# Two layers of an RWKV-style block: where VectorE scales level 1 against its first use of pair sums

## The edit

In the VectorE program of a tile, the first use of pair sums (round 0) is moved ahead of the scaling of level 1. The two `if nxt` blocks become one. The other engines' programs are untouched, and so are the instructions of VectorE in number and kind. The opening, which prepares tile 0, keeps its old order.

```diff
@@ -1317,9 +1317,8 @@
                 toward(XC, MX[1], l, V_FR, s["fr_in"])
                 if nxt:
                     scale_level(m, 0)
+                    first_pairs(m, ln, 0, 1)
                     scale_level(m, 1)
-                    first_pairs(m, ln, 0, 1)
-                if nxt:
                     first_pairs(m, ln, 1, 3)
                 if nxt:
                     scale_level(m, 2)
```

## The computation

```python
xa = _ln(x, ln1_w, ln1_b)
sx = concatenate([state_row, xa[:, :-1]], axis=1) - xa
t  = tanh((xa + sx * maa_x) @ maa_w1).reshape(B, L, 5, -1)
m  = einsum('blfd,fdc->blfc', t, maa_w2)             # five mixes: w, k, v, r, g
w  = exp(-exp(time_decay + tanh(xw @ decay_w1) @ decay_w2))
r, k, v, g = xr @ Wr.T, xk @ Wk.T, xv @ Wv.T, silu(xg @ Wg.T)
def step(s, inp):                                    # s: 16 x 16 for each head
    a = k[:, None] * v[None, :]
    out = einsum('bhs,bhst->bht', r, u * a + s)
    return a + w[:, None] * s, out
x  = x + (groupnorm(outs) * g) @ Wo.T
xc = _ln(x, ln2_w, ln2_b)
x  = x + sigmoid(xr2 @ fWr.T) * (square(relu(xk2 @ fWk.T)) @ fWv.T)
```

## Baseline

| | before |
|---|---|
| median of 3 runs | 930.24 us (928.84 to 936.27) |
| the profiled execution's own time | 931.64 us |
| its span | 929.8 us |
| TensorE matmul busy | 877.6 us (94%) |
| VectorE busy | 682.1 us (73%) |
| ScalarE busy | 312.6 us (34%) |
| GpSimd busy | 287.0 us (31%) |
| chain that ended last | TensorE 85%, VectorE 9%, issue 3% |

### Its profile

One profiled execution on the slowest core, in us unless ns is written; L12 is line 12 of the kernel. 1 busy time (PEld: TensorE's weight loads), 2 busy tenths in 40 slices (PEclk: granted clock), 3 DMA queues, 4 the chain that ended last, 5 costly groups with the idle time before them and its releaser, 6 DMA issues.

```text
span 929.8 us, 15416 instructions
## 1 busy us (share of the span) xinstructions
PE 877.6 (94%) x6016; PEld 617.3 (66%) x6016; DVE 682.1 (73%) x1170; ACT 312.6 (34%) x507; POOL 287.0 (31%) x195
## 2 busy tenths in 40 slices
PE   6997999899989999899998999899998999989888
PEld 4774787548775687647875487756876478754754
DVE  4449857877687867788787876978678885788562
ACT  2244123432433324442334324333144422343132
POOL 0454112722235122532226312352225322273000
PEclk9798999999999999999999999999999999999999
DMA  9400000000000003300010300000000000000000
GB/s 341 171 1 1 2 1 0 1 1 0 0 0 0 1 1 111 116 1 2 1 45 14 123 2 1 0 2 23 0 0 0 0 24 2 0 1 22 3 1 23
DMA packets 5076, 24.13 MB, mean 26 GB/s; under 512 B 608, under 2 KB 1248, under 8 KB 2848
## 3 DMA queue, kind: packets, MB, share of 16 engines
q1 hardware_dynamic: 5024, 23.41, 6.9%
HBM read 21.31 MB, written 2.10 MB: 25 GB/s over the span
## 4 chain that ended last, share of the span: by engine, by line
PE 85%; DVE 9%; issue 3%; ACT 1%; DMA 0%; POOL 0%; DVEq 0%; SPq 0%; ACTq 0%; POOLq 0%
PE PT L566 16%; PE EX L688 7%; PE PO L575 7%; PE PO L566 6%; PE EX L700 6%; PE PM L575 5%; PE PO L715 5%; PE PO L584 5%; PE PM L624 5%; PE PT L665 4%; PE PM L566 4%; PE EX L638 2%; PE PO L827 2%; PE PM L608 2%; DVE XC L1003 1%
## 5 line engine op out<-in xcount | busy, mean ns | idle before, releaser
L274 POOL TENSOR_TENSOR MX<-MX,XA 128x1024 f32<-128x1024 f32 x32 | 72.3, 2270 | 261.7 <-DVE MX L1023 139.2
L306 POOL TENSOR_TENSOR PR<-RB,KB 128x512 f32<-128x512 f32 x80 | 100.6, 1269 | 66.5 <-PE EX L688 34.2
L688 PE MATMUL EX<-PR,CONST 64*64 64x512 f32 (+1 forms) x352 | 59.9, 603 | 23.2 <-issue 12.2
L1073 DVE TENSOR_TENSOR RB<-RB,WT 128x512 f32<-128x512 f32 x56 | 51.5, 919 | 23.7 <-ACT KB L420 14.9
L566 PE MATMUL PT<-MX,Wg 128*128 128x256 f32 x256 | 66.2, 410 | 0.1
L1097 DVE TENSOR_TENSOR QB<-EX,VB 128x512 f32<-128x512 f32 x56 | 38.6, 689 | 35.0 <-PE EX L688 34.4
L566 PEld LDWEIGHTS PT<-MX,Wg 128*128 128x128 f32 x256 | 50.3, 202 | 14.1 <-issue 6.7
L419 ACT ACTIVATE RB<-RB 128x512 f32<-128x512 f32 x56 | 36.3, 648 | 69.5 <-DVE KB L1044 41.1
L566 PE MATMUL PT<-MX,Wk 128*128 128x256 f32 x256 | 59.4, 390 | 0.0
L566 PE MATMUL PT<-XC,Wv 128*128 128x256 f32 x256 | 58.6, 382 | 0.0
L575 PE MATMUL PO<-Wo,XM 128*128 128x512 f32 x128 | 57.1, 599 | 0.0
(11 more groups left out here) (189 smaller groups left out, 1819.9 us busy)
## 6 DMA issues: line engine op xcount, KB each, us to landing
Wk<-squares SPq DMA_DIRECT2D x2, 1024.0 KB, 7.4
Wv<-squares SPq DMA_DIRECT2D x2, 1024.0 KB, 7.2
Wr<-squares SPq DMA_DIRECT2D x2, 1024.0 KB, 8.1
Wg<-squares SPq DMA_DIRECT2D x2, 1024.0 KB, 9.1
Wo<-squares SPq DMA_DIRECT2D x2, 1024.0 KB, 11.2
Wfk<-squares SPq DMA_DIRECT2D x2, 1024.0 KB, 12.0
Wfr<-squares SPq DMA_DIRECT2D x2, 1024.0 KB, 13.3
Wfv<-squares SPq DMA_DIRECT2D x2, 1024.0 KB, 14.2
```

The lines of the kernel that those rows point to most:

```text
L274: nc.gpsimd.tensor_tensor(mx[:, :, :, :], mx[:, :, :, :], XA[:, :, :, 1:T + 1], ALU.add).then_inc(s["mixed"], 1)
L306: nc.gpsimd.tensor_tensor(o[:, :].rearrange("p (k t s) -> p k t s", t=h, s=h), r.unsqueeze(3).broadcast_to(shape), k.unsqueeze(2).broadcas ...
L688: last = nc.tensor.matmul(EX[h][to:to + 64, j * BT:j * BT + wide], heads, PR[BUFFER[PAIRS[p][h]]][rows, lo_col:lo_col + wide], start=True, ...
L1073: last = nc.vector.tensor_tensor(halves(RB[(i + 1) % 4][:, :], h)[1], halves(RB[i % 4][:, :], h)[1], wl.unsqueeze(2).broadcast_to([P, nk, ...
```

## Expected

The prediction took TensorE, busy for 94% of the span, to bound the kernel. Of a possible 3.8 us per tile from wait and clock, 3.2 us stays; seven tiles give 22 us, so 909 us, likely between 902 and 918.

## Timing with the edit

The edit saved 1.3% of the run time.

The changed kernel takes 919.1 us (median of four runs, 916.99 to 934.27), the kernel before 930.25 us; the ratio is 0.9865, with a 95% interval of 0.9831 to 0.9900, which is 12.6 us at 930.24 us (9.3 to 15.7 by the interval). The ratio leaves a disturbed run of the changed kernel out (934.27 us), the median has it in. So the gain is 11 to 13 us, where 21 to 22 were forecast. The median lies 1.1 us above the forecast range of 902 to 918 us; the time by the ratio, 917.7 us, lies just inside it.

A forecast was written before the change was run, and what follows sets the result against it.

The forecast's parts named there:

- The wait ahead of the second round: TensorE, before its second round of pair sums: the wait of 2.61 us shrinks to some 0.3 us in each tile.
- The new wait: TensorE, before the third round: the second use, behind level 1's scaling, ends near 387.5 us; 3.2 of 3.8 us stays.
- Nothing downstream: Behind the changed stretch VectorE is paced by TensorE, and nothing there takes the gain of 3.2 us per tile back.
- The step that failed: Eight Wg matmuls behind the wait: with the wait gone the clock holds, 1.99 instead of 3.53 us, another 1.5 us.

## Review

### Why the prediction was half right

Some words first. TensorE sums the pairwise products in nine rounds (`sum_pairs`). The second round (`sum_pairs(m, 1, 2)`) can't start before VectorE's first use has read the first one, and the third (`sum_pairs(m, 2, 3)`) not before VectorE's second use has read the second. Seven tiles prepare a next one and have these rounds in them. A tile is measured from one gate multiplication (line 1281) to the next, which gives six full tiles, and "at full clock" means a granted clock of 1.00 over all of it. The transition tile is the third of the six, in which the first weights of the second layer are loaded.

**The main cause of the gain: TensorE starts its third round of pair sums about 1.7 us earlier in each of the seven tiles that prepare a next one.** In the first tile, which is at full clock in both kernels, that round starts 34.63 us after the gate multiplication in the kernel before and 32.98 us after it in the changed one, and the tile takes 107.38 and 105.7 us. (In the seventh tile the clock is full in both kernels up to this round, and it starts 1.85 us earlier, 32.63 against 34.48.) Seven tiles of 1.7 us are 11.9 us, and the ratio of 0.9865 is 12.6 us. Two kernels bear it out: with VectorE's old order and dummy matmuls in the wait, the round started at 34.66 us and the tile took 107.33 us; with the new order and the second round held back by dummy matmuls, it started at 33.96 us and the tile took 106.63 us. The four starts and the four lengths move together to 0.1 us. So do those of a fifth: with dummy matmuls ahead of the first tile, the transition tile of the changed kernel ran at full clock, with its third round at 32.63 us and 105.31 us long.

That 11.9 and 12.6 lie so close is in part luck. The spans of the two traces also differ by 12.6 us, but 10.4 of that were won in the six full tiles, 0.2 behind the seventh gate multiplication (139.39 and 139.16 us, at granted clocks of 0.99 and 0.98), and 1.9 in the opening ahead of the first (138.42 and 136.49 us). The change doesn't touch the opening, whose length went from 135.6 to 142.3 us in the traces of these kernels.

**The wait ahead of the second round was read rightly.** The forecast was that it shrinks from 2.6 to about 0.3 us, since VectorE's first use no longer stands behind the scaling of level 1. It measured 0.22 to 0.26 us, where the kernel before had 2.6 to 2.8.

**The new wait was seen, and was a bit larger.** The forecast put the third round at 0.5 us or so behind the end of the Wg matmuls, because the second use now stands behind level 1's scaling. TensorE waited 0.48 us there in three tiles, the transition tile among them, and 0.80 us in the other four. When the second use was moved ahead of that scaling as well, the wait was gone and the round started 0.55 to 0.86 us earlier.

**Nothing downstream took these 1.7 us back,** as forecast: in the tiles at full clock they arrive whole at the next gate multiplication.

**The step that failed is the clock.** The prediction read from one tile that the eight Wg matmuls between the second and the third round take 3.53 instead of 1.99 us at a low clock behind the wait. It counted those 1.5 us in each of seven tiles, and expected the clock to hold once the wait was gone: 10.8 us of the 22. Both halves were wrong:

- The low clock behind the wait stood in four of the seven tiles, in both traces of the kernel before. The wait is 2.6 to 2.8 us in the other three too, and there the Wg matmuls took 1.99 us, at a granted clock of 1.00 (2.4 GHz).
- In the changed kernel those Wg matmuls took 1.99 us in all seven tiles, but it lost as much elsewhere. Over the six full tiles the low clock cost the kernel before 7.7 us (651.99 us in all, less 6 x 107.39). It cost the changed one 7.6 us (641.55 us, less 6 x 105.66), and 9.2 us in a second trace of it. Most of that is a stretch of 13.6 us at 1.2 GHz in the transition tile, 85 us behind the gate multiplication. With 5.7 us of dummy matmuls ahead of the first tile, the transition tile ran at full clock and the long stretch stood two tiles later.

So the clock's share of the gain was 10.8 us in the forecast and about nothing in the measurement. The sum that holds is 7 x 1.7 = 11.9 us, which gives 918.3 us. That the time by the ratio, 917.7 us, still touches the range of 902 to 918 us is owed to the width of the range, not to the forecast of 909 us.

The Trainium skill, page "TensorE: Matmul & The Clock Gate", Part 1, has it that "activity releases the throttle". The same page's section Terms puts the penalty at about the throttled time times (1 - K/N), a half at 1.2 GHz. For the price the trace comes near: 13.6 us of low clock made the tile 6.1 us longer, where a half would be 6.8 (an estimate by the page's rule). For the cause it doesn't show it that plainly: TensorE was busy for all 3 us ahead of such a stretch and all through it, and dummy matmuls in the wait of 2.6 to 2.8 us moved the low stretches and made the kernel 0.5% slower.

**What stays open** is what brings the long low stretches on. It was shown that they come back at the same place in a second trace of the same kernel, that the long one of the changed kernel stands elsewhere when dummy matmuls run ahead of the first tile (one experiment), and that over six tiles the low clock costs 6.6 to 11.2 us (the sum of the six less six times the tile at full clock, in the five kernels that have such a tile). The time since the start of the run doesn't decide their place alone: in the two traces of the changed kernel the tiles begin 4.9 us apart (136.49 and 141.42 us), and the long stretch stands in the same tile. It wasn't shown what TensorE does ahead of them that makes the difference; many of the matmuls there are short ones of 32 rows, but so they are in the tiles that stayed at full clock.

### What to carry to other kernels

Read a wait's price from a stretch at full clock and the clock's price apart from it, over all repetitions of the stretch and not from one: here the wait stood in seven tiles and the low clock behind it in four. Do not book a regained clock as gain when the engine is as busy as here (94% of the span before the change): the low stretches may only move. And follow a shortened wait to the next point that the same engine has to reach; the second round came 2.5 us earlier, the third 1.7, and the tile followed the third.

### What the runs showed of the hardware

- **The granted clock repeats with the kernel.** Two traces of the kernel before have low stretches in the same tiles, at tile lengths that agree to 0.02 us; the two of the changed kernel agree to 0.02 us in five tiles out of six, and in the first of the six one has a low stretch more (107.30 us against 105.73).
- **TensorE's clock fell to 1.2 GHz for 13.6 us with the engine 100% busy.** Less idle time did not mean more clock: with both uses of pair sums moved ahead of level 1's scaling, TensorE's waits on line 688 were the fewest among the kernels without dummy matmuls, and the granted clock was 0.965 to 0.967 in all four runs, against 0.976 to 0.978 in the better runs of the changed kernel.
- **The same VectorE multiplication took 0.69 or 1.76 us.** On line 1044 the 128x512 multiplication of `KB` took 1.76 us while GpSimd was multiplying (376.23 to 379.21 us in the changed kernel's trace). It took 0.69 us when both uses of pair sums were put ahead of it, where GpSimd was idle at that time. But the multiplication ahead of it, on line 1073, took 0.69 us (from 377.38) with GpSimd at work as well, so GpSimd being busy doesn't decide it alone. That is read from the traces and was not tested by itself.
